# A decoder on one core: self-attention in 32-row quadrants, two score passes, transposed probabilities as stationary blocks

### What does this kernel compute?

```python
x = x + _L0_attn_ref(_layernorm(x, axis=-1), L0_attn_W_qkv, L0_attn_W_o)
...
def _L0_attn_ref(x, W_qkv, W_o):
    qkv = jnp.einsum('bsm,qhdm->qbhsd', x, W_qkv)
    Q, K, V = (qkv[0], qkv[1], qkv[2])
    scale = 1.0 / np.sqrt(dk)
    scores = jnp.einsum('bhqd,bhkd->bhqk', Q, K)
    causal_mask = jnp.triu(jnp.ones((S, S), dtype=bool), k=1)
    scores = jnp.where(causal_mask, NEG_INF, scores) * scale
    attn = jax.nn.softmax(scores, axis=-1)
    ctx = jnp.einsum('bhqk,bhkd->bhqd', attn, V)
    concat = jnp.transpose(ctx, (0, 2, 1, 3)).reshape(B, S, H * dk)
    return jnp.einsum('bsf,df->bsd', concat, W_o)
```

### What was edited?

In stage A each head gets a quadrant of 32 partitions: the projections come with every head's 8 columns three times (high part, and the rounding residues), so that one fp32r matmul over 32 rows does what three over 128 did. Two heads are a pair. A first pass makes scores with queries on partitions, and VectorE takes the maxima of both heads at once. The maxima, split in two parts, are transposed and added into spare rows of `QS`, opposite rows of ones in `KK`. A second pass makes the scores again with keys on partitions and the maximum already subtracted. ScalarE takes the exponential straight into SBUF, GpSimd zeroes what lies past the diagonal, and blocks of 128x128 of it are stationary while the head's 16 value columns move (8 values, a column of ones for the sum, zeros). The output is normalised, transposed and projected once per slot. The loop has 4 steps for each pair of heads and 18 steps of offset, 82 a round. The resets of the masked values go.

```diff
-FIRST = [("A", 0, "T"), ("A", 0, "Q"), ("A", 0, "K"), ("A", 0, "V")]
+FIRST = [("A", 0, "T"), ("A", 0, "K0"), ("A", 0, "Q0")]
...
-STEPS = {"A": 2 * UNITS + 12, "B": SLOTS * H + 8, "C": SLOTS * MT0 + 6, "D": 2 * UNITS + 20,
+STEPS = {"A": 4 * SLOTS * PAIRS + 18, "B": SLOTS * H + 8, "C": SLOTS * MT0 + 6, "D": 2 * UNITS + 20,
...
# TensorE
-                            mm(score[i % 3][:, 0:nk], Qmh[:, i % 4, :], KTh[:, s, 0:nk], start=True, stop=False)
-                            mm(score[i % 3][:, 0:nk], Qmh[:, i % 4, :], KTl[:, s, 0:nk], start=False, stop=False)
-                            mm(score[i % 3][:, 0:nk], Qml[:, i % 4, :], KTh[:, s, 0:nk], start=False, stop=False)
-                            mm(score[i % 3][:, nk - P:nk], ident_b, causal_b, start=False,
-                               stop=True).then_inc(rs["a_s"], 1)
...
-                            for k in range(j // H % T + 1):
-                                last = tr(bank[2 + j % 2][:, k * P:k * P + P], Pa[:, j % 3, k * P:k * P + P], ident)
...
-                                last = mm(bank[4 + g % 2][:, 0:P], Vm[:, k, h * P:h * P + P],
-                                          PTa[:, j % 3, k * P:k * P + P], start=(h == 0 and k == 0),
-                                          stop=(h == H - 1 and k == qt))
...
+                    def rows(t, h):
+                        at = QROWS * (2 * (t % 2) + h)
+                        return slice(at, at + QROWS)
+                    def keys_first(t, n, h, kt, at):
+                        g = t % PAIRS // 2
+                        width = S - kt * P
+                        return mm(bank[4 + n % 2][:, at:at + width], KK[rows(t, h), g, kt * P:kt * P + P],
+                                  QS[rows(t, h), g, kt * P:S], start=True, stop=True)
                     for i in range(STEPS["A"]):
+                        r = i % 4
+                        t, ts, tv = i // 4, i // 4 - 3, i // 4 - 4
+                        nk = (r + 1) * P
+                        if i < 4 * SLOTS * PAIRS:
...
+                            if i >= 2:
+                                pe.wait_ge(rs["a_max"], i - 1)
+                            for h in range(2):
+                                mm(bank[2 * (i % 2) + h][:, 0:nk], QS[rows(t, h), g, r * P:r * P + P],
+                                   KK[rows(t, h), g, 0:nk], start=True, stop=False)
+                        if 0 <= ts < SLOTS * PAIRS:
+                            n = FILLS * ts + (0, 2, 3, 4)[r]
...
+                            if n >= 2:
+                                pe.wait_ge(rs["a_exp"], n - 1)
+                            if r == 0:
+                                keys_first(ts, n, 0, 0, 0).then_inc(rs["a_st"], 1)
+                                if n:
+                                    pe.wait_ge(rs["a_exp"], n)
+                                keys_first(ts, n + 1, 1, 0, 0).then_inc(rs["a_st"], 1)
+                            elif r < 3:
+                                keys_first(ts, n, r - 1, 1, 0)
+                                keys_first(ts, n, r - 1, 3, 3 * P).then_inc(rs["a_st"], 1)
+                            else:
+                                keys_first(ts, n, 0, 2, 0).then_inc(rs["a_st"], 1)
+                                pe.wait_ge(rs["a_exp"], n)
+                                keys_first(ts, n + 1, 1, 2, 0).then_inc(rs["a_st"], 1)
+                        if i < 4 * SLOTS * PAIRS:
+                            for h in range(2):
+                                last = mm(bank[2 * (i % 2) + h][:, nk - P:nk], ident_b, causal_b, start=False, stop=True)
+                            last.then_inc(rs["a_s"], 1)
+                        if 0 <= tv < SLOTS * PAIRS:
...
+                                pe.wait_ge(rs["a_sel"], 4 * tv + 4)
...
+                                for kt in range(qt + 1):
+                                    q = PT_AT[kt] + (qt - kt) * P
+                                    last = mm(bank[6][:, o:o + VC], PT[tv % 2][:, h, q:q + P],
+                                              Vs[s][:, kt, 2 * (tv % PAIRS) + h, :], start=(kt == 0), stop=(kt == qt))
...
# ScalarE
-                            av(Pa[:, i % 3, 0:nk], score[i % 3][:, 0:nk], ACT.Exp, bias=nmax[:, i % 4:i % 4 + 1],
-                               accum_out=ssum[:, g % 2, h:h + 1]).then_inc(rs["a_exp"], 1)
...
+                                act.wait_ge(rs["a_st"], n + 1)
...
+                                o, w = 512 * (f // 2), 512 if f < 4 else 256
+                                av(PT[ts % 2][:, f % 2, o:o + w], bank[4 + n % 2][:, 0:w], ACT.Exp, scale=float(DK) ** -0.5).then_inc(rs["a_exp"], 1)
...
# VectorE
-                            v.tensor_copy(PTa[:, j % 3, 0:nk], bank[2 + j % 2][:, 0:nk]).then_inc(rs["a_ptc"], 1)
...
-                                    ins = v.tensor_scalar(q_to[:, k % 4, :], q_from[:, s, qt * P:qt * P + P],
-                                                          headmask[:, h:h + 1], 1.0, ALU.mult, ALU.mult)
...
-                            v.tensor_reduce(nmax[:, i % 4:i % 4 + 1], score[i % 3][:, 0:nk], AX.X, ALU.max,
-                                            negate=True).then_inc(rs["a_max"], 1)
...
+                            dst = M4[:, t // 2 % 2, r, :].rearrange("p (j c) -> p j c", c=QROWS)[:, q:q + 2, 3 * DK]
+                            both = score2[i % 2][:, :, 0:(r + 1) * P]
+                            v.tensor_reduce(dst, both, AX.X, ALU.max, negate=True).then_inc(rs["a_max"], 1)
+                        if i >= 24 and i % 8 == 0:
...
+                            chain(v.reciprocal(rinv[:], o[:, :, :, DK]))
+                            v.tensor_tensor(Oa.rearrange("p t (h c) -> p t h c", c=DK)[:, :, 4 * (G % NG):4 * (G % NG) + 4, :],
+                                            o[:, :, :, 0:DK], rinv[:].unsqueeze(3).broadcast_to([P, T, 4, DK]),
+                                            ALU.mult).then_inc(rs["a_o"], 1)
...
# GpSimd
-                        g.tensor_scalar(Qmh[:, i % 4, :], QTh[:, s, qt * P:qt * P + P], headmask[:, h:h + 1], 1.0,
-                                        ALU.mult, ALU.mult)
...
+                            for kt, exps in {0: ((0, 2),), 2: ((1, 4), (3, 4)), 3: ((2, 6),)}[r]:
+                                block = PT[ts % 2][:, :, PT_AT[kt]:PT_AT[kt] + P]
+                                pool.wait_ge(rs["a_exp"], FILLS * ts + exps)
+                                g.affine_select(block, block, [[0, 2], [1, P]], ALU.is_ge, 0.0, base=0,
+                                                channel_multiplier=-1).then_inc(rs["a_sel"], 1)
```

More of the change, by code:

```diff
@@ L51 @@
 QLO, QHI = MAGIC - 128.0, MAGIC + 127.0
-VHALF = T * H * (P + DK) // 2
+QROWS = 32
+PAIRS = H // 2
+NG = H // 4
+VC = 16
+PT_W = 1280
+PT_AT = (0, 512, 1024, 896)
+FILLS = 6
 VSTRIDE = H * (P + DK)
@@ L65, in _place @@
     PIECES[stage].setdefault(step, []).append(piece)
-FIRST = [("A", 0, "T"), ("A", 0, "Q"), ("A", 0, "K"), ("A", 0, "V")]
[L69 to L72, removed]
+FIRST = [("A", 0, "T"), ("A", 0, "K0"), ("A", 0, "Q0")]
+PIECE_BANK = {("A", 0, "K0"): 4, ("A", 0, "Q0"): 5, ("A", 0, "K1"): 6, ("A", 0, "K2"): 6}
+for _i, _s, _p in ((1, 0, "K1"), (2, 0, "Q1"), (4, 0, "V"), (5, 0, "K2"), (6, 0, "Q2"), (11, 0, "K3"), (13, 0, "Q3"),
+                   (14, 1, "T"), (21, 1, "V"), (22, 1, "K0"), (23, 1, "Q0"), (30, 1, "K1"), (31, 1, "Q1"),
+                   (38, 1, "K2"), (39, 1, "Q2"), (46, 1, "K3"), (47, 1, "Q3")):
+    _place("A", _i, "A", _s, _p)
+for _g in range(2 * NG):
+    _place("A", 8 * _g + 9, "A", _g // NG, f"M{_g % NG}")
+    if _g == NG - 1:
+        _place("A", 51, "A", 0, "oT")
+        _place("A", 53, "A", 0, "oW")
+_place("A", 15, "B", 0, "ctx")
+_place("A", 16, "B", 0, "V0")
+_place("A", 18, "B", 0, "V1")
+_place("A", 24, "B", 1, "ctx")
+for _s in range(SLOTS):
+    _place("A", 19 + 8 * _s, "E", _s, "kv")
+    _place("A", 20 + 8 * _s, "E", _s, "fold")
+_place("A", 62, "B", 0, "T")
+for _n, _i in enumerate((67, 68, 69, 70, 71, 72, 73, 75)):
+    _place("A", _i, "B", 0, f"K{_n}")
+_place("B", 1, "A", 1, "oT")
+_place("B", 3, "A", 1, "oW")
 for _n in range(8):
-    _place("A", 60 + 2 * _n, "B", 0, f"K{_n}")
     _place("B", 3 + 2 * _n, "B", 1, f"K{_n}")
-_place("A", 58, "B", 1, "ctx")
 _place("B", 12, "B", 1, "V0")
 _place("B", 18, "B", 1, "V1")
[L79 to L84, removed]
 _place("B", 10, "B", 1, "T")
@@ L138, with bank_free_at @@
 assert len(NTH) == len(ORDER)
+def bank_free_at(p):
+    n = NTH[p]
+    if p[0] == "A" and p[2][0] in "QKM" or n == 0:
+        mine = PIECE_BANK.get(p, 7)
+        before = [NTH[q] for q in ORDER[:n] if PIECE_BANK.get(q, 7) == mine]
+        return max(before + [0]) + 1 if n else 0
+    return n
 def ln_no(stage, s):
@@ L189, in constants @@
     put(f, CF, "before", np.tile((e[None, :] < e[:, None]).astype(np.float32).reshape(1, -1), (P, 1)))
+    part = p % QROWS // DK
+    sign_q, sign_k = np.where(part == 2, -1.0, 1.0), np.where(part == 1, -1.0, 1.0)
```

(182 more changed lines are left out.)

172 lines of the change are left out of this document (31 added, 141 removed).

### What did one profiled run look like?

How to read it: one execution, slowest core, us unless ns; L and a number is a source line. 1 busy time by engine, 2 the same in 40 slices (tenths; PEclk the granted TensorE clock), 3 DMA queues, 4 the chain that set the end, 5 groups by cost and what they waited for, 6 DMA issues and landing times.

```text
span 1657.2 us, 29840 instructions
## 1 busy us (share of the span) xinstructions
PE 1450.7 (88%) x9158; PEld 1064.1 (64%) x9158; DVE 1177.4 (71%) x3178; ACT 864.2 (52%) x1962; POOL 670.8 (40%) x1205
## 2 busy tenths in 40 slices
PE   4999999989777677999859999999897776779997
PEld 3889877754344455777658898677444444557775
DVE  5878754445798866888757787544458988668886
ACT  2534434433788654666534344344328886546654
POOL 3413211210678643444434141212107787445444
PEclk9999999999899887999969999999998997879999
DMA  5000000000000010111000000000000000101110
GB/s 231 2 1 2 2 1 1 1 1 1 1 2 2 1 39 13 52 39 48 19 28 2 2 2 2 1 1 1 1 0 2 2 2 1 39 20 45 52 40 26
DMA packets 16810, 30.05 MB, mean 18 GB/s; under 512 B 1465, under 2 KB 7047, under 8 KB 16391
## 3 DMA queue, kind: packets, MB, share of 16 engines
q1 hardware_dynamic: 16647, 28.08, 5.2%
HBM read 27.02 MB, written 1.05 MB: 17 GB/s over the span
## 4 chain that ended last, share of the span: by engine, by line
PE 35%; POOL 6%; DVE 4%; issue 3%; ACT 2%; POOLq 0%; DVEq 0%; ACTq 0%
PE bank L676 4%; POOL shared_bd L1554 3%; PE bank L665 2%; PE bank L842 2%; PE bank L700 2%; PE bank L721 2%; PE bank L709 2%; PE bank L844 2%; PE bank L830 2%; PE bank L843 2%; PE bank L831 2%; PE bank L832 2%; PE bank L654 1%; PE bank L656 1%; PE bank L655 1%
## 5 line engine op out<-in xcount | busy, mean ns | idle before, releaser
L1585 POOL TENSOR_SCALAR hidden_r<-shared_bd 128x512 fp32r<-128x512 f32 x256 | 187.7, 734 | 224.8 <-ACT shared_bd L1035 198.4
L1035 ACT ACTIVATE shared_bd<-bank,small 128x512 f32<-128x512 f32 x256 | 176.2, 689 | 188.4 <-DVE hidden_r L1438 141.9
L951 ACT ACTIVATE shared_acf<-bank,nmax 128x128 f32<-128x128 f32 (+3 forms) x256 | 135.2, 528 | 218.5 <-DVE nmax L1271 213.6
L1438 DVE TENSOR_TENSOR hidden_r<-shared_bd,hidden_r 128x512 fp32r<-128x512 f32 x256 | 188.1, 749 | 57.9 <-POOL hidden_r L1585 57.8
L1554 POOL TENSOR_SCALAR shared_bd<-shared_bd,drin 128x512 bf16<-128x512 f32 x256 | 196.0, 766 | 68.2 <-DVE drin L1384 49.9
L790 PE MATMUL bank<-cb,shared_bd 128*128 128x128 bf16 x1024 | 110.1, 235 | 90.0 <-POOL shared_bd L1554 52.5
L1021 ACT ACTIVATE shared_bd<-shared_bd 128x512 f32<-128x512 f16 x256 | 159.7, 625 | 51.9 <-DVE shared_bd L1396 27.1
L676 PE MATMUL bank<-shared_acf,masked_v 128*128 128x128 f32 x1280 | 185.2, 276 | 0.0
L790 PEld LDWEIGHTS bank<-cb,shared_bd 128*128 128x128 bf16 x1024 | 66.9, 103 | 168.3 <-POOL shared_bd L1554 134.1
L1244 DVE COPY shared_acf<-bank 128x128 f32<-128x128 f32 (+3 forms) x256 | 125.1, 489 | 69.9 <-PE bank L665 68.6
L676 PEld LDWEIGHTS bank<-shared_acf,masked_v 128*128 128x128 f32 x1280 | 164.4, 193 | 0.0
(11 more groups left out here) (250 smaller groups left out, 3618.4 us busy)
## 6 DMA issues: line engine op xcount, KB each, us to landing
w1F<-in_f_w SPq DMA_DIRECT2D x32, 256.0 KB, 2.6
w2F<-in_f_w SPq DMA_DIRECT2D x32, 256.0 KB, 2.6
wBk<-in_b_wk SPq DMA_DIRECT2D x1, 1536.0 KB, 13.0
wBq<-in_b_wq SPq DMA_DIRECT2D x1, 1024.0 KB, 9.6
out<-shared_acf SPq DMA_DIRECT2D x4, 256.0 KB, 2.4
X<-in_x SPq DMA_DIRECT2D x4, 256.0 KB, 2.8
cb<-in_const_b SPq DMA_DIRECT2D x1, 928.0 KB, 5.9
small<-in_w_small SPq DMA_DIRECT2D x1, 709.0 KB
```

What stands on the lines that cost most here:

```text
L951: av(Pa[:, i % 3, 0:nk], score[i % 3][:, 0:nk], ACT.Exp, bias=nmax[:, i % 4:i % 4 + 1], accum_out=ssum[:, g % 2, h:h + 1]).then_inc(rs["a_ ...
L1035: av(hid1[:, i % 2, :], score[i % 3][:], ACT.Gelu, bias=b1F[:, e * FT1 + f:e * FT1 + f + 1]) \
L1438: v.tensor_tensor(hl[:, j % 3, :], hid1[:, j % 2, :], hh[:, j % 3, :], ALU.subtract) \
L1585: g.tensor_scalar(hh[:, i % 3, :], hid1[:, i % 2, :], 1.0, 1.0, ALU.mult, ALU.mult).then_inc(rs["f_hi"], 1)
```

### How fast was the old version?

| what | us |
|---|---|
| median of 3 runs (lowest to highest) | 1661.37 (1659.71 to 1663.90) |
| the profiled execution: its span | 1657.2 |
| busy in it: PE, PEld, DVE, ACT, POOL | 1450.7, 1064.1, 1177.4, 864.2, 670.8 |
| exponentials of stage A: first start, last start in the first round, last start in the second | 30.4, 222.9, 1045.3 |

### What was predicted before the run?

TensorE was to bound stage A: 110 us of work, about 125 us a round with imperfect overlap, instead of 202. Saving 2 x (202 - 125) = 154 us gave 1507 us, range 1445 to 1580.

### Faster or slower?

Slower: a run takes 10.5% more time than it did.

| | before | after |
|---|---|---|
| median, us (runs) | 1661.54 (4) | 1835.78 (4), 1833.66 to 1837.12 |
| span of the profiled execution, us | 1657.2 | 1832.1 |
| mean granted clock of TensorE over the span | 0.952 | 0.807 (in the other three runs 0.807, 0.886, 0.804) |
| first transpose of stage A to first projection of stage B, us, rounds 1 and 2 | 209.1, 209.1 | 287.7, 290.8 |
| first to last projection of stage B, us, rounds 1 and 2 | 106.3, 106.2 | 112.8, 112.7 |

The kernel became slower: ratio 1.1054, 95% interval 1.1041 to 1.1067. Of the 174.9 us by which the span grew, stage A holds 78.6 + 81.7 = 160.3 and the start of stage B 2 x 6.5 = 13. The clock column has no entries before some 28 us of these two traces and counts that stretch as 1.00. Why one run reads 0.886 at the same time is not shown.

What follows compares the result with a forecast made beforehand.

Steps and rivals of the forecast that it cites:

- The new stage runs at full clock, with TensorE idle only in part: Stage A: about 110 us of TensorE work in about 125 us a round, priced at full-clock durations, without full overlap.
- The sum: TensorE work in stage A: 85 us for sixteen pairs plus about 25 us of projections, maxima turns and pieces, 110 a round.
- the strongest way to slower: Stage A: waits on exponentials lower the clock, 215 us a round, about 1690 us in all; chance of slower 0.07.
- 110 us of work become near 200: Stage A at the lower clock: a round's 110 us of TensorE work takes near 200 us, with waits 215.
- Twenty value matmuls cost 2.2 us a pair of heads: Stage A value matmuls: spacing near 0.11 us each, so 2.2 us of the 5.3 us of TensorE work per pair.
- A step takes 1.7 us and a round 125: Stage A loop: 1.7 us a step, with twelve light steps ahead and eighteen behind, about 125 us a round.
- 77 were forecast: Stage A saving per round: from about 202 us to 125, giving 154 us over two rounds.
- a margin for poor overlap: Stage A: double-buffered score banks and fixed order prevent full overlap, so about 125 us a round against 110 of TensorE work.
- The load sets the cost of a value matmul, not the columns: Value matmuls: the weight load sets the spacing near 0.11 us, so 16 moving columns cost the same as 96.
- Two score passes cost 1.3 us each: Stage A scores per pair of heads: two passes of 2560 columns at 0.24 us per 512, about 1.3 us a pass.
- VectorE and ScalarE come close to binding: Stage A: 3.3 us of VectorE and 3.2 us of ScalarE a pair; with pieces both reach 80 to 95 us a round.
- Its maxima cost what was forecast: VectorE in stage A: the joint maxima of a pair of heads should sum to 3.3 us.

### Why was the prediction wrong?

The main cause of the slowdown is TensorE's clock. From 42 us to the end of the new stage A in the first round, and through nearly all of it in the second, it is granted 0.50, in the steady part with TensorE busy in 28.58 of 30 us; the steps are bound by TensorE alone there, so that the stage takes 288 and 291 us instead of 209 in each round. What holds the clock down is above all that the value matmuls move 16 columns behind each load of a 128x128 float32 block. With 128 columns moving behind the same loads, and nothing else changed in number or order, the clock was 0.90 to 1.00 in each stretch of 30 us from 60 to 210 us, the stage took 196.6 us, and the kernel 1638.0 instead of 1835.8 us. That kernel leaves out the separation of the heads in the attention output, so it shows the cause and is no replacement.

- *The new stage runs at full clock, with TensorE idle only in part.* This is the step that failed. The sum took every duration from rows at full clock. The half clock was named, as the strongest way to slower, with waits as its cause and a time of 1690 us. The kernel before has that level: its clock is 0.50 from 828 to 850 us, where TensorE idles 16.47 us before 843.18, and four records of 512 float32 columns then take 3.57 us (844.95 to 848.53), against 0.86 for two at full clock (256.83 to 257.69). That 110 us of work become near 200 was the author's estimate. The cause was wrong in its main part: with matmuls added in the first 16 steps alone, the value matmuls began at full clock and the clock fell beneath them while TensorE was busy in 6.00 of 6 us (1820.2 us). Falls come near waits too: the first of the change is at 41 us, next to a wait of 1.16 us, before any value matmul; with 128 rows the clock stayed at 1.00 over a wait as long. But in the second round, where the clock was at 0.50 in both kernels when the value matmuls began, it was at 0.96 in the 5 us from 874 with 128 columns and still at 0.50 with 16.
- *Twenty value matmuls cost 2.2 us a pair of heads.* Mis-sized by two: the eight in the row that this was read from are records, and a float32 value matmul leaves two. The 640 value matmuls of the change leave 1280 records. At full clock ten records, five matmuls, took 1.09 us with 16 columns and 1.18 with 128, so a pair costs 4.4 to 4.7 us and a round 35 to 40 us more than the sum of TensorE's work had. The same error made the 1690 too low.
- *A step takes 1.7 us and a round 125.* With the clock mostly back the stage took 196.6 us, only 209.1 - 196.6 = 12.5 us a round less than before where 77 were forecast, and the kernel 1638.0 us; so the forecast had a second fault. A plain step at full clock took 1.82 us (131.47 to 133.29). That is near the forecast by luck: the value matmuls were dearer and the score passes cheaper than the sum had them, and a margin for poor overlap took up the rest. What was short is the rest of the stage. In the first round 40.2 us passed before the first value matmul, at half clock, and TensorE waited 10.4 us ahead of value matmuls; with these waits, projections, other small jobs and short dips of the clock the 64 steps behind took 155.2 us, 2.42 us each. How much each of these holds was not taken apart.
- *The load sets the cost of a value matmul, not the columns.* Nearly right for the price: 16 and 128 columns differ by 0.09 us in ten records at full clock. That the load sets it was the author's reading. That the columns set the clock was not in it.
- *Two score passes cost 1.3 us each.* Too dear: the four matmuls of a step sit in four quadrants and run beside each other, 0.42 us a step at full clock and 0.73 at half. Undoing that, with 128 rows in both passes, doubled their time and still made the kernel faster than the change, 1779.5 us in one run, because the clock was higher in parts: the 32-row form is a second, smaller contributor, and the one at work ahead of the value matmuls.
- *VectorE and ScalarE come close to binding.* They did not: VectorE was busy in 8.4 of 30 us in the steady part of the change and in 15.2 of 30 with the clock back up. Its maxima cost what was forecast, 105.0 us over both rounds.
- What stays open: why 1024 added columns in each step held the clock until the first wait but seldom brought it back once it had fallen (1857.5 us), where widening the value matmuls did. The runs show that it is so, and no more. Widths between 16 and 128 were not tried.

The busy share did not tell the two kernels apart: with 16 columns 28.58 us of 30 held 132 records at 0.50, and with 128 columns 28.90 us of 30 held 252 at 0.99.

### What carries over to other kernels?

Before a wide moving operand is traded for a narrow one behind many weight loads, ask what TensorE's clock will do: here it stayed at 0.50, and the other matmuls of the stage grew dearer (0.42 to 0.73 us for the four score matmuls of a step, 1.05 to 1.95 for a projection). The busy share did not show it (28.58 of 30 us), only the granted clock did. Moving more columns behind the same load was nearly free here (0.118 against 0.109 us a record), and the clock was 0.90 to 1.00. When a price is read from a row with a count, check that count against the number of calls in the code: the float32 value matmuls here left two records each.

### What did the runs show of the hardware?

- With 16 moving columns behind 128x128 float32 blocks and 32-row score matmuls, the granted clock stayed at 0.50 for over 200 us at a stretch with TensorE busy (in 231.80 of the 240 us from 60 us on); from 320 us on, 11 us into the next stage, where 512 columns move, it was 1.00 again.
- With 128 columns in the value matmuls a clock of 0.50 went to 0.96 (874 to 879 us) within 7 us of their start (872.30 us, second round). With 16 columns, started at 967.57 us, it was still 0.50 from 970 to 980 us.
- With added bf16 matmuls of 512 columns the clock was 1.00 for 25 us of the 16-column value matmuls (60.5 to 86 us); it fell after a wait of 1.39 us, to 0.50 from 92 to 98 us.
- A float32 value matmul took 0.22 us at full clock and 0.42 at half, with 16 columns; 128 columns took 0.24 at full clock and 0.44 at half.
- Four 32-row matmuls in different quadrants start within 0.01 us of each other and are done in 0.73 us at half clock; over 128 rows the same four take 1.43.
